# Second attention layer: scores, maximum, exponential, sums and normalising by halves of the heads

**Trace summary.** How to read it: one execution, slowest core, us unless ns; L and a number is a source line. 1 busy time by engine, 2 the same in 40 slices (tenths; PEclk the granted TensorE clock), 3 DMA queues, 4 the chain that set the end, 5 groups by cost and what they waited for, 6 DMA issues and landing times.

```text
span 974.0 us, 15044 instructions
## 1 busy us (share of the span) xinstructions
PE 894.8 (92%) x5236; PEld 611.9 (63%) x5236; DVE 635.7 (65%) x888; ACT 519.6 (53%) x902; POOL 315.2 (32%) x263
## 2 busy tenths in 40 slices
PE   6889999889998788799999999997999999789998
PEld 3444544567774565578888557885776468646665
DVE  4576665289884454678787556646997588446554
ACT  5566676456655333455556533434666356535554
POOL 4302000335533222436462002123662033405551
PEclk9799999799999999899999998998999999969999
DMA  7000000101110000100100000000111000001000
GB/s 267 1 2 2 2 2 1 50 22 34 43 65 0 1 1 2 65 33 33 65 0 32 1 1 1 1 2 33 33 32 43 1 1 2 22 22 36 36 15 22
DMA packets 7114, 24.96 MB, mean 26 GB/s; under 512 B 1424, under 2 KB 1808, under 8 KB 6800
## 3 DMA queue, kind: packets, MB, share of 16 engines
q1 hardware_dynamic: 7056, 24.19, 7.2%
HBM read 23.66 MB, written 0.52 MB: 25 GB/s over the span
## 4 chain that ended last, share of the span: by engine, by line
PE 70%; DVE 17%; ACT 6%; issue 5%; DVEq 1%; POOL 1%; DMA 0%; ACTq 0%; SPq 0%
PE ps L902 7%; PE ps L904 7%; PE ps L903 7%; PE ps L922 4%; PE ps L924 3%; PE ps L923 3%; PE ps L473 3%; PE ps L919 3%; PE ps L491 3%; PE ps L539 2%; PE ps L443 2%; DVE ib L1672 2%; DVE hl L1942 2%; PE ps L802 2%; PE ps L386 2%
## 5 line engine op out<-in xcount | busy, mean ns | idle before, releaser
L1942 DVE TENSOR_TENSOR hl<-hb,hh 128x512 fp32r<-128x512 f32 x176 | 175.6, 998 | 15.2 <-ACT hh L1304 14.7
L902 PE MATMUL ps<-xh,Wh 128*128 128x512 f32 x352 | 167.1, 475 | 8.0 <-DVE hb L1926 4.9
L904 PE MATMUL ps<-xh,Wl 128*128 128x512 f32 x352 | 141.8, 403 | 0.0
L903 PE MATMUL ps<-xl,Wh 128*128 128x512 f32 x352 | 141.2, 401 | 0.0
L1445 POOL CAST Wh<-W 128x512 fp32r<-128x512 f32 (+2 forms) x64 | 47.0, 735 | 276.2 <-PE ps L904 130.3
L1284 ACT ACTIVATE gs<-ps 128x512 f32<-128x512 f32 x112 | 66.9, 598 | 93.0 <-PE ps L904 93.0
L1926 DVE TENSOR_TENSOR hb<-ps,gs 128x512 f32<-128x512 f32 x112 | 77.1, 688 | 43.8 <-ACT gs L1284 41.8
L1304 ACT ACTIVATE hh<-hb 128x512 fp32r<-128x512 f32 x160 | 99.9, 624 | 7.6 <-DVE hb L1926 3.6
L1455 POOL TENSOR_TENSOR x<-x,tt 128x512 f32<-128x512 f32 x56 | 78.1, 1395 | 66.0 <-DVE tt L1957 36.1
L1447 POOL TENSOR_TENSOR Wl<-W,Wh 128x512 fp32r<-128x512 f32 (+2 forms) x64 | 93.6, 1463 | 5.1
L1365 POOL TENSOR_TENSOR pw<-pw,col 128x1232 f32<-128x1232 f32 (+1 forms) x16 | 41.4, 2586 | 164.7 <-DVE col L1591 164.7
(11 more groups left out here) (264 smaller groups left out, 1688.5 us busy)
## 6 DMA issues: line engine op xcount, KB each, us to landing
W<-in_w SPq DMA_DIRECT2D x8, 768.0 KB, 4.2
W<-in_w SPq DMA_DIRECT2D x8, 576.0 KB, 3.6
W<-in_w SPq DMA_DIRECT2D x8, 512.0 KB, 3.1
W<-in_w SPq DMA_DIRECT2D x8, 384.0 KB, 3.0
wa<-in_wa SPq DMA_DIRECT2D x1, 2048.0 KB, 10.6
wa<-in_wa SPq DMA_DIRECT2D x1, 1024.0 KB, 12.6
x<-in_x SPq DMA_DIRECT2D x1, 512.0 KB, 4.0
wa<-in_wa SPq DMA_DIRECT2D x2, 256.0 KB, 4.6
```

Source lines behind the costliest of these rows:

```text
L902: pe.matmul(o, Wh[p][:, ws], xh[:, hs], start=True, stop=False)
L903: pe.matmul(o, Wh[p][:, ws], xl[:, hs], start=False, stop=False)
L904: m = pe.matmul(o, Wl[p][:, ws], xh[:, hs], start=False, stop=True)
L1942: v.tensor_tensor(hl[:, i % 4, :], hb[:, i % 4, :], hh[:, i % 4, :].bitcast(F32), ALU.subtract).then_inc(hl_s, 1)
```

**Timings so far.**

| | us |
|---|---|
| median of 3 runs | 971.34 |
| lowest, highest | 964.37, 972.34 |
| the profiled execution, its time | 976.02 |
| the profiled execution, its span | 974.0 |
| busy in it: TensorE (PE) / VectorE (DVE) / ScalarE (ACT) / GpSimd (POOL) | 894.8 / 635.7 / 519.6 / 315.2 |
| granted clock of TensorE, mean | 0.958 |

**Reference program.**

```python
x = x + tanh(g_xattn[1]) * L1_xattn(layernorm(x), ctx, ctx, pad_mask, attn_mask, ...)

def L1_xattn(query, key, value, key_padding_mask, attn_mask, Wq, bq, Wk, bk, Wv, bv, Wo, bo):
    E, H, D = 128, 16, 8                      # B = 8, T = 128, S = 77
    q = (query @ Wq.T + bq).reshape(B, T, H, D).transpose(0, 2, 1, 3)
    k = (key   @ Wk.T + bk).reshape(B, S, H, D).transpose(0, 2, 1, 3)
    v = (value @ Wv.T + bv).reshape(B, S, H, D).transpose(0, 2, 1, 3)
    scores = einsum('bhtd,bhsd->bhts', q, k) * D ** -0.5
    scores = where(pad, -inf, scores + attn_mask)
    out = einsum('bhts,bhsd->bhtd', softmax(scores, axis=-1), v)
    return out.transpose(0, 2, 1, 3).reshape(B, T, E) @ Wo.T + bo
```

**Change tried.** The four banks are treated as two pairs. Scores, maximum, lowering, exponential, sums, reciprocal and shares are each done for heads 0 to 7 and for heads 8 to 15 apart (h = 0, 1), each with a semaphore count of its own. The scores of a half wait for the exponential of that half of the batch before. TensorE's order becomes: scores of half 0, transposes 0 and 1, scores of half 1, lowering of half 0, transposes 2 and 3, lowering of half 1, the projection, the values. ScalarE takes each half's exponential between its copies, and VectorE takes the sums after its copies. The products for the bias stay fp32 products with the identity.

```diff
--- before.py
+++ after.py
@@ -789,32 +789,32 @@
                     pe.wait_ge(k1_s, h + 1)
                     pe.matmul(ps[:, 6 + h, :], wa[1][:, 0:128], xn[:, h * HALF:h * HALF + HALF], start=True, stop=True).then_inc(q1_ps, 1)
 
-            def dense_scores(b):
+            def dense_scores(b, h):
                 pe.wait_ge(q1_s, b // 4 + 1)
                 pe.wait_ge(km1_s, b + 1)
+                pe.wait_ge(ir_s, 1)
                 if b:
-                    pe.wait_ge(e1_s, b)
-                for g in range(4):
+                    pe.wait_ge(e1_s, 2 * b - 1 + h)
+                for g in (2 * h, 2 * h + 1):
                     rows = slice(32 * g, 32 * g + 32)
                     pe.matmul(ps[:, g, 0:4 * SP], q1[rows, b * S:b * S + S], km1[rows, b, :, :].rearrange("p j s -> p (j s)"),
                               start=True, stop=False)
-                for g in range(4):
+                for g in (2 * h, 2 * h + 1):
                     m = pe.matmul(ps[:, g, 0:4 * SP].rearrange("p (j s) -> p j s", s=SP), ident,
                                   bias1[:, b, :].unsqueeze(1).to_broadcast([128, 4, SP]), start=False, stop=True)
                 m.then_inc(f1_ps, 1)
 
-            def dense_lower(b):
-                pe.wait_ge(mx_s, b + 1)
-                pe.wait_ge(ir_s, 1)
-                for g in range(4):
+            def dense_lower(b, h):
+                pe.wait_ge(mx_s, 2 * b + h + 1)
+                for g in (2 * h, 2 * h + 1):
                     m = pe.matmul(ps[:, g, 0:4 * SP].rearrange("p (j s) -> p j s", s=SP), identr[:],
                                   neg1[:, b % 2, 4 * g:4 * g + 4].unsqueeze(2).to_broadcast([128, 4, SP]), start=False, stop=True, skip_group_check=True)
                 m.then_inc(m1_ps, 1)
 
             def dense_turn(b, g):
                 n = 4 * b + g
-                if g == 0:
-                    pe.wait_ge(pn_s, b + 1)
+                if g % 2 == 0:
+                    pe.wait_ge(pn_s, 2 * b + g // 2 + 1)
                 if b or g >= 2:
                     pe.wait_ge(ta1_s if g % 2 == 0 else tv1_s, 2 * b + g // 2)
                 for i in range(4):
@@ -842,19 +842,24 @@
             def attention_dense():
                 dense_queries()
                 pe.wait_ge(q1_s, 2)
-                dense_scores(0)
-                dense_lower(0)
+                for h in range(2):
+                    dense_scores(0, h)
+                for h in range(2):
+                    dense_lower(0, h)
                 for b in range(1, B + 1):
                     if b < B:
-                        dense_scores(b)
-                    if b >= 2:
-                        dense_project(b - 2)
+                        dense_scores(b, 0)
                     dense_turn(b - 1, 0)
                     dense_turn(b - 1, 1)
                     if b < B:
-                        dense_lower(b)
+                        dense_scores(b, 1)
+                        dense_lower(b, 0)
                     dense_turn(b - 1, 2)
                     dense_turn(b - 1, 3)
+                    if b < B:
+                        dense_lower(b, 1)
+                    if b >= 2:
+                        dense_project(b - 2)
                     dense_values(b - 1)
                 dense_project(B - 1)
 
@@ -1211,11 +1216,12 @@
                     act.wait_ge(q1_ps, h + 1)
                     act.activation(q1[:, h * HALF:h * HALF + HALF], ps[:, 6 + h, :], ACT.Identity, bias=v1(BQ1)).then_inc(q1_s, 1)
 
-            def dense_exp(b):
-                act.wait_ge(m1_ps, b + 1)
+            def dense_exp(b, h):
+                act.wait_ge(m1_ps, 2 * b + h + 1)
                 if b >= 2:
                     act.wait_ge(tp1_ps, 4 * (b - 1))
-                act.activation(p1[:, b % 2, :, :].rearrange("p (u h) s -> p u (h s)", u=4), ps[:, 0:4, 0:4 * SP], ACT.Exp).then_inc(e1_s, 1)
+                act.activation(p1[:, b % 2, 8 * h:8 * h + 8, :].rearrange("p (u h) s -> p u (h s)", u=2), ps[:, 2 * h:2 * h + 2, 0:4 * SP],
+                               ACT.Exp).then_inc(e1_s, 1)
 
             def dense_turned(b, g):
                 act.wait_ge(tp1_ps, 4 * b + g + 1)
@@ -1235,16 +1241,19 @@
 
             def attention_dense():
                 dense_queries()
-                dense_exp(0)
+                for h in range(2):
+                    dense_exp(0, h)
                 for b in range(1, B + 1):
                     if b >= 2:
                         dense_weighed(b - 2)
                     dense_turned(b - 1, 0)
                     if b < B:
-                        dense_exp(b)
+                        dense_exp(b, 0)
+                    dense_turned(b - 1, 2)
+                    if b < B:
+                        dense_exp(b, 1)
                     if b >= 2:
                         dense_projected(b - 2)
-                    dense_turned(b - 1, 2)
                 dense_weighed(B - 1)
                 dense_projected(B - 1)
 
@@ -1418,10 +1427,11 @@
                         g.tensor_tensor(wo41[:], wa[1][:, 384:512].unsqueeze(1).to_broadcast([128, 4, 128]),
                                         pick1.unsqueeze(2).to_broadcast([128, 4, 128]), ALU.mult).then_inc(wo1_s, 1)
 
-            def dense_shares(b):
-                g.wait_ge(sum_s, b + 1)
-                P = p1[:, b % 2, :, :]
-                g.tensor_tensor(P, P, sum1[:, b % 2, 1, :].unsqueeze(2).to_broadcast([128, 16, SP]), ALU.mult).then_inc(pn_s, 1)
+            def dense_shares(b, h):
+                g.wait_ge(sum_s, 2 * b + h + 1)
+                heads = slice(8 * h, 8 * h + 8)
+                P = p1[:, b % 2, heads, :]
+                g.tensor_tensor(P, P, sum1[:, b % 2, 1, heads].unsqueeze(2).to_broadcast([128, 8, SP]), ALU.mult).then_inc(pn_s, 1)
 
             def split_weights(l, p, j):
 
@@ -1488,7 +1498,8 @@
                 if l == 1:
                     dense_keys()
                     for b in range(B):
-                        dense_shares(b)
+                        for h in range(2):
+                            dense_shares(b, h)
                     split_layer(l)
                     continue
                 for b in range(B):
@@ -1770,20 +1781,22 @@
                     v.wait_ge(v1_ps, h + 1)
                     v.tensor_copy(v1b[:, 4 * h:4 * h + 4, :], ps[0:SK, 4 + h, :]).then_inc(v1_s, 1)
 
-            def dense_top(b):
-                v.wait_ge(f1_ps, b + 1)
+            def dense_top(b, h):
+                v.wait_ge(f1_ps, 2 * b + h + 1)
                 if b >= 2:
-                    v.wait_ge(m1_ps, b - 1)
-                v.tensor_reduce(neg1[:, b % 2, :].rearrange("p (u h) -> p u h", u=4), ps[:, 0:4, 0:4 * SP].rearrange("p u (h s) -> p u h s", s=SP),
+                    v.wait_ge(m1_ps, 2 * b - 3 + h)
+                v.tensor_reduce(neg1[:, b % 2, 8 * h:8 * h + 8].rearrange("p (u h) -> p u h", u=2),
+                                ps[:, 2 * h:2 * h + 2, 0:4 * SP].rearrange("p u (h s) -> p u h s", s=SP),
                                 AX.X, ALU.max, negate=True).then_inc(mx_s, 1)
 
-            def dense_sums(b):
-                v.wait_ge(e1_s, b + 1)
+            def dense_sums(b, h):
+                v.wait_ge(e1_s, 2 * b + h + 1)
                 if b >= 2:
-                    v.wait_ge(pn_s, b - 1)
-                v.tensor_reduce(sum1[:, b % 2, 0, :], p1[:, b % 2, :, :], AX.X, ALU.add).then_inc(su_s, 1)
-                v.wait_ge(su_s, b + 1)
-                v.reciprocal(sum1[:, b % 2, 1, :], sum1[:, b % 2, 0, :]).then_inc(sum_s, 1)
+                    v.wait_ge(pn_s, 2 * b - 3 + h)
+                heads = slice(8 * h, 8 * h + 8)
+                v.tensor_reduce(sum1[:, b % 2, 0, heads], p1[:, b % 2, heads, :], AX.X, ALU.add).then_inc(su_s, 1)
+                v.wait_ge(su_s, 2 * b + h + 1)
+                v.reciprocal(sum1[:, b % 2, 1, heads], sum1[:, b % 2, 0, heads]).then_inc(sum_s, 1)
 
             def dense_turned(b, g):
                 v.wait_ge(tp1_ps, 4 * b + g + 1)
@@ -1792,13 +1805,20 @@
                 v.tensor_copy(pt1[:, g, :], ps[0:SK, 5, :]).then_inc(tv1_s, 1)
 
             def attention_dense():
-                dense_top(0)
+                for h in range(2):
+                    dense_top(0, h)
+                for h in range(2):
+                    dense_sums(0, h)
                 for b in range(1, B + 1):
-                    dense_sums(b - 1)
                     if b < B:
-                        dense_top(b)
+                        dense_top(b, 0)
                     dense_turned(b - 1, 1)
+                    if b < B:
+                        dense_top(b, 1)
                     dense_turned(b - 1, 3)
+                    if b < B:
+                        dense_sums(b, 0)
+                        dense_sums(b, 1)
 
             def attention(l):
                 if l == 0:
```

**Outcome.** Faster: a run takes 1.0% less time than it did.

| | before | after |
|---|---|---|
| median of 4 executions, us | 971.84 (964.37 to 976.27) | 959.29 (958.14 to 961.49) |
| span of the profiled execution, us | 974.0 | 958.0 |
| mean granted clock in it | 0.958 | 0.971 |

The ratio is 0.9896, with a 95% interval of 0.9848 to 0.9943: about 1% faster. Of the 16.0 us between the two traces only half lie in the second attention. Cut into stretches (up to the first score product of the second attention, from there to the last copy of its output, and the rest), the traces read as follows, before first. The columns are the stretch, its length, the busy time and number of instructions of PE, PEld, DVE, ACT and POOL, the granted clock, the DMA share and GB/s.

What follows compares the result with a forecast made beforehand. TensorE was taken to bound the second attention's steady part. Steady batches 5 us, front 2.5 and end 2 sum to 9.5 us, cut to 9 for overlooked waits: 962.5 us, range 956 to 969.

Steps and rivals of the forecast that it cites:

- the steady batches: Steady part of the second attention: net gain about 0.75 us a batch, over six or seven batches 5 us.
- TensorE becomes gapless: Second attention, steady batch: new order hides the 1.16 us copy wait; longer TensorE groups cover the other waits.
- The price of the halves: Score products in pairs: 0.55 to 0.6 us each against 0.81 us for all four, adding 0.35 us a batch.
- The two ends: First and last batches of the second attention: halving bare waits gives 2.5 us in front and 2 us behind.

**Why the prediction was right, and which of its terms were not.**

The forecast was 962.5 us, 956 to 969, with faster by over 1% and within 1% nearly even; 959.29 us was measured, a ratio of 0.9896.

**Main cause.** The second attention fell from 77.92 to 70.02 us: 3.24 us at its front (up to the first batch's product with the values), 2.09 us in the six steady batches behind it, 2.57 us at its end. In the steady batches TensorE lost its whole wait, 6.96 us, but its own work grew by 4.87 us. The front's gain comes from the halves alone: with the halves and the projection at its old place the front took the same 12.48 us. The steady batches and the end gained only with both parts of the change. With the projection moved alone the attention took 77.00 us; with the halves and the projection at its old place 76.45 us, the steady batches being 1.52 us longer than before the change and the end 0.25 us (an estimated 2.1 us of it a lower clock). Neither kernel differed from the one before by more than the timing's uncertainty (ratios of 0.998).

**TensorE becomes gapless: right.** The prediction read a wait of 1.16 us a batch for a copy of transposes and said that the second lowering and the projection would cover it. After the change TensorE is busy for all of the steady 48.81 us. The copy was not that of the last transposed group, as the prediction had it, but ScalarE's of the third, which stood behind the exponential (1.21 us) and the copy of the projection (0.36 us). ScalarE's order changed together with TensorE's, and no run takes the two apart; but VectorE's copy of the last group ended only 0.38 us before ScalarE's, so ScalarE's order alone could save an estimated 0.4 of the 1.16 us at most. The two parts of the change need each other: moved alone, the projection hides the copy but uncovers VectorE's maximum (0.68 us of idle time on TensorE; a batch 8.23 us). Once the maximum is halved, and the second half's scores cover the first half's maximum, the projection is free to move. Halves without the move leave a wait of 0.53 us and a batch of 8.74 us.

**The price of the halves: too small.** The prediction put the score products in pairs at 0.55 to 0.6 us a pair instead of 0.81 us for all four, +0.35 us a batch, and a gain of 0.75 us a batch, 5 us in all. A batch fell only from 8.49 to 8.13 us. A pair of products of 32 rows takes 0.72 us on the chain where four take 0.74: the four run side by side, so a group of two saves almost nothing against one of four, and the second pair adds 0.70 us. To this come 0.20 us by which the two bias products of a half (four instructions) take longer right behind products of 32 rows than behind transposes (1.25 and 1.05 us). With the four score products put together again, and all else halved, a batch took 7.23 us: the second pair costs 0.90 us a batch. So the sum is 1.16 us of wait removed, 0.90 us of work added, and about 0.1 us less in the lowering and the values.

The Trainium skill, "TensorEngine Tiling (Array Packing)", Key Properties, says that tiles run matmuls in parallel and that a change of the tiling mode drains TensorE. The trace agrees with the first by 0.72 us for two and 0.74 for four; the 0.20 us would fit the second, but that is not shown: those bias products also add into the banks that the score products have just written, and no run here takes the two apart.

**The two ends: the sum near, a part of the cause missed.** 4.5 us were forecast for front and end, 5.8 us came. Halving put VectorE, ScalarE and GpSimd to work on one half while TensorE has the other. What the prediction left out is the clock: before, TensorE's waits at the two ends went with granted clocks of 0.89 and 0.85 (means of the two levels, 2.4 and 1.2 GHz), and after the change both are at 1.00. The bias products of the second batch had taken 4.00 us there, against 2.37 in the steady part at full clock: 1.6 us of the 3.24 at the front. Eight transposes at the end had taken 2.00 us, against 1.10: 0.9 us of the 2.57. So by these rows the shorter waits themselves gave an estimated 3.3 us, less than the 4.5 forecast, and the clock the other 2.5.

**The rest of the 12.5 us between the medians.** The attention gives 7.9 us. The rest of the kernel has the same instructions before and after, took 582.2 and 573.7 us in the two traces, and 572.2 us in the kernel with only the projection moved, whose attention was hardly shorter. Nineteen further executions of the kernel before ran from 962.26 us (granted clock 0.973) to 976.29 us (0.956). Against their median, 968.09 us, the change is worth 8.8 us, near the 7.9 that the attention shows, and the other kernels come out likewise: 1.1 us with the projection moved alone (0.9 in the attention), 0.8 us with the halves and the projection at its old place (1.5), 12.5 us with the scores together (14.5). So about 3.8 of the remaining 4.6 us are the difference between 971.84, the median of the four executions first compared, and 968.09. That it comes from the clock of those executions is argued from this spread and not shown by itself. The Trainium skill, "TensorE: Matmul & The Clock Gate", Part 1 (What's actually happening), calls the number of slowly clocked products run-variable for one and the same kernel. The nineteen executions agree in that their granted clocks run from 0.956 to 0.977; the slow products in them were not counted.

**How near the forecast came is in part luck.** The mechanism, a hidden copy and shorter ends, is as forecast. But of the terms of its sum the steady batches gave 2.1 us instead of 5, the ends 5.8 instead of 4.5 with help from the clock, and 4.6 of the measured 12.5 us do not lie in the attention at all.

**What to carry to other kernels.**

Before a stage is cut into halves, look for work on the limiting engine that does not halve: here two narrow products cost what four did, the halving 0.90 us a batch, and issuing just them together while all else stayed halved took the attention from 70.0 to 63.5 us (the kernel from 959.29 to 955.61). A group of independent work (here the projection) covers whichever wait it is put in front of, and moving it uncovers the one that it stood before; so read every wait of a period again for the new order. Where the executions of one kernel differ by 14 us, set the forecast against the stage's own length in the traces, not only against a median of four.

**What the runs showed of the hardware that was not expected.**

- Two fp32 products of 32 rows by 312 columns take 0.72 us on the chain, four on different rows 0.74 us, and two whole-height fp32 products (four instructions) took 1.25 us right behind them, 1.05 us behind transposes.
- Waits of TensorE at the ends of the attention went with a lower clock in some kernels and not in others. The mean granted clock of the end stretch was 0.76 with the halves and an early projection (TensorE idle for 2.42 of 11.55 us), 0.85 in the kernel before (2.65 of 11.30) and 1.00 after the change (2.00 of 8.73); what decides it is not shown. In the first of these the last sixteen transposes took 3.45 us, while groups of eight take 1.04 us at full clock.
